# The first graph convolution of a GNN kernel: one subtraction per turn moved up in VectorE's order

## The chip, the cores and the metric

The kernel runs on one core of one Trainium2 chip. Its time is the device time of one execution in microseconds (us). The kernel before the change took 4081.02 us, the median of 3 runs (4072.3 to 4092.36).

The engines have these names in the rows: PE is TensorE (PEld its weight loads), DVE is VectorE, ACT is ScalarE, POOL is GpSimd, SP is SyncE, which here only issues transfers.

## The reference

Four graph networks follow each other over one graph of 3125 nodes with 64 features and 100,000 edges; each adds to its input and normalizes. The change touches the second one, and of its four transformer convolutions the first:

```python
q, k, v = h @ Wq + bq, h @ Wk + bk, h @ Wv + bv
logits = jnp.sum(q[dst] * k[src], axis=-1) / jnp.sqrt(d)
m = jax.ops.segment_max(logits, dst, num_segments=n)
e = jnp.exp(logits - m[dst])
s = jax.ops.segment_sum(e, dst, num_segments=n)
agg = jax.ops.segment_sum((e / s[dst])[:, None] * v[src], dst, num_segments=n)
h = relu(layernorm(agg + h @ Ws + bs))
```

Between two nodes there can be no edge, one or several. The kernel works densely: for every pair (node, source) it holds the number of edges between them, adds the logarithm of this number to the score, and takes a softmax over all 3125 sources. A pair without an edge gets a value so low that its exponential is zero.

## The kernel before

The program is a row of phases with a barrier between them: setup, messages of the first network, its nodes (`node_phase`), four convolutions (`conv_phase` with l = 0 to 3), and the phases of the third and fourth network. Each engine has its own instruction list in a phase, written out by hand; engines meet only through semaphores. An instruction list is worked off in the order in which it is written, so a wait holds up everything behind it on that engine.

In `conv_phase` a chunk is 128 target nodes, one per partition; there are NC = 25 chunks, and the loop's turn c carries several chunks in different stages of work. For l = 0 alone the logarithms of the counts must be made, and chunk k passes through these steps:

- POOL gathers two 128 x 3200 tables from a prefix sum over the edges, `logs` (line 991, into one of 3 buffers) and `before` (line 995, into one of 2 buffers). Each holds 1.6 MB. The gather into `logs` waits (lines 988 and 989) until the peaks of chunk k-3 have been taken and until the copy of chunk k-3 from the same buffer has been stored to memory. In POOL's list the two gathers of chunk k stand ahead of the root (lines 1236 and 1238) for the norm of chunk k-6.
- DVE subtracts `before` from `logs` (`vector_counts`, line 1006). This is the difference of the counts. It waits for both gathers (lines 1003 and 1004).
- ACT takes the logarithm in two halves (`scalar_logs`, line 1012), behind a wait for the difference.
- DVE makes the value of the empty pairs very low, in two halves (`vector_logs`, line 1018: the first and second evening).
- SP stores the finished 1.6 MB to memory for the three later convolutions (line 957), behind the second evening.
- DVE adds the scores that PE has put into PSUM and keeps the maxima, in four pieces (`vector_peak`, line 1100, peaks 0 to 3), and reduces them to one negative maximum (`vector_neg`, lines 1106 and 1109).
- ACT takes the exponential in two halves (line 1070), PE turns it in seven groups (line 1025), DVE copies groups 1, 3, 5 (line 1114) and ACT groups 0, 2, 4, 6 (line 1064) to SBUF, PE applies them to the values (line 1043) and folds the sums (line 1352).
- DVE joins (`join`, lines 1463 to 1470: denominator, sum plus skip term, statistics) and finishes (`finish`, lines 1475 to 1479) the chunk.

In turn c, DVE works on the peaks of chunk c+2, the evenings of c+3, the difference of c+4, the join of c-1 and the finish of c-2. PE's turn is: turn groups 0 to 2, `look(0)`, a wait for `read_back`, `look(1)`, apply groups 0 and 1, turn 3 and 4, apply 2, turn 5, apply 3, turn 6, `look(2)`, `look(3)`, fold, apply 4 to 6. `look(b)` makes the scores (lines 1312 and 1315) for peak b of chunk c+2. `read_back` is raised inside the join of the previous turn, at DVE's line 1467 between lines 1466 and 1468; the sums folded by PE and the scores of `look(1)` share a PSUM bank. ACT's turn is: group 0, the logarithm of chunk c+3, group 2, stage, exponential of c+1 first half, groups 4 and 6, second half, sums.

Of the kernel before, what the change touches and what calls it, by code (L numbers as in the profile page):

```python
# [1171 lines left out]
def conv_phase(nc, io, dram, keep, l):  # L1172

    with phase(nc, f"c{l}") as ph:
# [4 lines left out]
        sm = Softmax(nc, ph, dram, l, ring=3, buffers=3, unroll=3, ahead=2, counts=(l == 0), whole=False)  # L1179
# [214 lines left out]
        def _(dve):  # L1394
# [55 lines left out]
            def stage_steps(c, part):  # L1450

                if type(c) is int and c < 0:
                    return Steps(dve, dv, 0)
                return Steps(dve, dv, c * PER + (JOIN, JOIN + FINISH, PER + JOIN - SETTLE, JOIN + FINISH)[part])
# [4 lines left out]
            def join(c, i, s):  # L1459
                a, m = joined[:, i % 3, :], moments[:, i % 3, :]  # L1460
                dve.wait_ge(sm.ready, 1)
                dve.wait_ge(sm.exped, c * 2 + 2)
                s.do(dve.tensor_scalar(den[:, :], sm.parts[:, ds(c * 2, 1)], sm.parts[:, ds(c * 2 + 1, 1)], 1e-30, ALU.add, ALU.max))
                s.do(dve.reciprocal(den[:, :], den[:, :]))
                dve.wait_ge(sm.folded, c + 1)
                s.do(dve.scalar_tensor_tensor(a, pa[:, 3, 0:F], den[:, 0:1], chunk(res, c), ALU.mult, ALU.add))
                dve.sem_inc(read_back, 1)
                s.do(dve.bn_stats(stats[:, :], a))
                dve.sem_inc(halved, 1)
                dve.bn_aggr(m, stats[:, :]).then_inc(spread_known, 1)  # L1470

            def finish(c, i, s):
                a, m = joined[:, i % 3, :], moments[:, i % 3, :]
                dve.wait_ge(spread_known, c + 1)
                s.do(dve.scalar_tensor_tensor(a, a, m[:, 0:1], weights["gain"][:, :], ALU.subtract, ALU.mult))
                dve.wait_ge(rooted, c + 1)
                s.do(dve.scalar_tensor_tensor(a, a, rstd[i % 3][:, 0:1], weights["offset"][:, :], ALU.mult, ALU.add))
                if l < 3:
                    s.mark(dve.tensor_scalar(chunk(keep["h"], c), a, 0.0, None, ALU.max))
                    return  # L1480
                s.do(dve.scalar_tensor_tensor(scaled[:, :], a, 0.0, chunk(keep["x"], c), ALU.max, ALU.add))
                s.do(dve.bn_stats(last_stats[:, :], scaled[:, :]))
                dve.sem_inc(halved, 1)
                dve.bn_aggr(last_moments[:, :], last_stats[:, :]).then_inc(last_known, 1)

            def settle(c, s):
                dve.wait_ge(last_rooted, c + 1)
                dve.wait_ge(last_known, c + 1)
                s.mark(dve.tensor_scalar(chunk(keep["x"], c), scaled[:, :], last_moments[:, 0:1], last_rstd[:, 0:1], ALU.subtract, ALU.mult))

            def body(c, i, earlier):

                def peak(b):
                    if sm.has(c + 2):
                        sm.vector_peak(dve, c + 2, i + 2, b, of_pair, scored)

                def logs(hf):
                    if l == 0 and sm.has(c + 3):
                        sm.vector_logs(dve, c + 3, hf)

                sm.vector_odd(dve, c, 1)
                peak(0)
                sm.vector_odd(dve, c, 3)
                peak(1)
                logs(0)
                sm.vector_odd(dve, c, 5)
                if i > 1:
                    finish(earlier(2), i - 2, stage_steps(earlier(2), 0))
                peak(2)
                peak(3)  # L1510
                if sm.has(c + 2):
                    sm.vector_neg(dve, c + 2, i + 2)
                logs(1)
                if i:
                    join(earlier(1), i - 1, stage_steps(earlier(2), 1))
                if l == 3 and i > 1:
                    settle(earlier(2), stage_steps(earlier(2), 2))
                if l == 0 and sm.has(c + 4):
                    sm.vector_counts(dve, c + 4)

            loop(dve, body)
            finish(NC - 2, NC - 2, stage_steps(NC - 2, 0))
            join(NC - 1, NC - 1, stage_steps(NC - 2, 1))
# [1069 lines left out]
```

## Time and profile before

| | |
|---|---|
| time, median of 3 runs | 4081.02 us |
| the profiled execution's own time | 4093.13 us |
| its span | 4091.2 us |
| mean granted clock of TensorE, share of 2.4 GHz | 0.824 |
| DVE busy, share of the span | 73% |
| PE busy | 67% |

The span is the stretch from the first to the last instruction of the profiled execution; the program's own time is 1.9 us longer. Busy shares are over the whole program. The stage that the change touches is a small part of it: the turns of the first convolution that hold a difference run from 1388 us to 1724 us (turns 0 to 20).

### The profile page before, as it was taken

How to read it: one execution, taken by the hardware profiler on the slowest of the kernel's cores; microseconds unless marked ns; L12 is line 12 of the kernel's file. 1: busy time of each engine (PE TensorE's matmuls, PEld its weight loads, DVE VectorE, ACT ScalarE, POOL GpSimd, SP SyncE). 2: the span in 40 equal slices, each digit the busy share in tenths (PEclk: the TensorE clock that was granted, in tenths of full speed). 3: DMA queues.
4: the chain of work that ended last, by engine and by line, in shares of the span. 5: the costliest groups of instructions: out<-in, count | busy, mean ns of one | idle time of the engine just before them, and what ended most of it. 6: DMA issues, size and time to landing. Idle time of an engine off the chain costs nothing. (4 is left out here: it accounts for less than half of the span.)

```text
span 4091.2 us, 61566 instructions
## 1 busy us (share of the span) xinstructions
PE 2758.8 (67%) x19291; PEld 2006.4 (49%) x19291; DVE 2985.5 (73%) x5285; ACT 1280.3 (31%) x2134; POOL 1958.2 (48%) x2041
## 2 busy tenths in 40 slices
PE   1355555555544677799999999816767576776397
PEld 1233333333322445456666666505656566665265
DVE  8477777777623788867767677638777778786897
ACT  0111111111111567645545555401111111111386
POOL 6677777777751133300000101277777777770300
PEclk9877777777756688899999999857777787787698
DMA  5377777777721688634244244234555555552253
GB/s 205 75 170 177 171 171 165 169 175 171 163 59 54 262 310 304 265 139 153 108 159 156 101 166 156 66 73 104 115 118 114 118 113 119 113 121 47 93 201 116
DMA packets 737114, 596.91 MB, mean 146 GB/s; under 512 B 486017, under 2 KB 676286, under 8 KB 713462
## 3 DMA queue, kind: packets, MB, share of 16 engines
q1 hardware_dynamic: 463588, 389.89, 34.2%
q0 software_dynamic: 62080, 138.85, 11.8%
q10 hardware_dynamic: 211282, 66.03, 6.7%
q8 instruction: 97, 1.59, 0.2%
q14 instruction: 67, 0.55, 0.0%
HBM read 393.96 MB, written 200.61 MB: 145 GB/s over the span
## 5 line engine op out<-in xcount | busy, mean ns | idle before, releaser
L523 POOL DMA_INDIRECT ms_got_s<-table_src,ms_st_src x782 | 797.1, 1019 | 247.8 <-issue 234.8
L1043 PE MATMUL c_pa<-c_esT,c_v 128*64 128x128 f32 (+1 forms) x5000 | 403.2, 288 | 78.2 <-DVE c_esT L1114 61.3
L1100 DVE CUSTOM_DVE_ANT_0 c_xs<-c_pa,c_logs 128x1024 f32<-128x1024 f32 (+1 forms) x400 | 379.5, 967 | 89.7 <-PE c_pa L1315 45.4
L2088 PE MATMUL sh_pin<-ident,sh_term 128*128 128x128 f32 x3200 | 417.5, 298 | 33.7 <-DVEq L2004 33.7
L2088 PEld LDWEIGHTS sh_pin<-ident,sh_term 128*128 128x128 f32 x3200 | 414.8, 215 | 35.7 <-DVEq L2004 35.7
L1236 POOL TENSOR_SCALAR c_variance<-c_moments 128x1 f32<-128x1 f32 x100 | 77.8, 778 | 682.9 <-DVE c_moments L1470 682.8
L1043 PEld LDWEIGHTS c_pa<-c_esT,c_v 128*64 128x64 f32 (+1 forms) x5000 | 279.3, 139 | 219.3 <-issue 120.0
L1025 PE MATMUL c_pa<-ident,c_xs 128*128 128x128 f32 x2500 | 376.8, 290 | 3.7 <-DVE c_res L1424 2.9
L1312 PE MATMUL c_pa<-c_kT,c_q_st 64*128 64x512 f32 (+1 forms) x800 | 345.0, 546 | 31.1 <-DVE c_peaks L1100 30.1
L653 PE MATMUL ms_pc<-ms_hot_l,ms_hot_x 128*125 128x256 bf16 (+1 forms) x1408 | 198.5, 299 | 207.4 <-DVE ms_hot_l L557 207.4
L653 PEld LDWEIGHTS ms_pc<-ms_hot_l,ms_hot_x 128*125 128x125 bf16 x1408 | 163.2, 172 | 335.5 <-issue 335.2
L1315 PE MATMUL c_pa<-c_kT,c_q_st 64*128 64x512 f32 x600 | 326.5, 646 | 0.0
L1025 PEld LDWEIGHTS c_pa<-ident,c_xs 128*128 128x128 f32 x2500 | 281.9, 145 | 76.0 <-issue 75.1
L1070 ACT ACTIVATE c_xs<-c_xs,c_neg 128x1536 f32<-128x1536 f32 x200 | 317.8, 1589 | 0.5
L574 DVE TENSOR_TENSOR ms_sums<-ms_pc,ms_sums 125x256 f32<-125x256 f32 x704 | 297.4, 422 | 27.7 <-DVE ms_run_max L598 9.6
L1064 ACT ACTIVATE c_esT<-c_pa 128x512 f32<-128x512 f32 (+1 forms) x400 | 204.2, 514 | 315.7 <-PE c_pa L1025 314.9
L1114 DVE COPY c_esT<-c_pa 128x512 f32<-128x512 f32 x300 | 206.3, 688 | 116.3 <-PE c_pa L1025 111.4
L1906 POOL DMA_INDIRECT sh_got_s<-sheaf_src,sg_st_src x254 | 247.0, 973 | 77.4 <-issue 77.1
L1906 POOL DMA_INDIRECT sh_got_s<-sheaf_src,sh_st_src x248 | 246.6, 995 | 75.6 <-issue 75.3
L2104 PE MATMUL sh_pout<-ident,sh_run 128*128 128x128 f32 x400 | 84.9, 351 | 230.5 <-ACT sh_out_t L2167 230.5
L1312 PEld LDWEIGHTS c_pa<-c_kT,c_q_st 64*128 64x128 f32 x800 | 135.3, 192 | 171.0 <-issue 141.3
L2019 DVE TENSOR_TENSOR_SCAN sh_run<-sh_cont,sh_run,sh_pin 128x512 f32<-128x512 f32 x100 | 128.0, 1280 | 110.0 <-PE sh_pin L2088 106.3
(387 smaller groups left out, 5530.6 us busy)
## 6 DMA issues: line engine op xcount, KB each, us to landing
c_logs<-logs SPq DMA_DIRECT2D x75, 1562.5 KB
prefix<-ms_sums SPq DMA_DIRECT2D x44, 1792.0 KB
logs<-c_logs SPq DMA_DIRECT2D x25, 1562.5 KB, 9.9
at_logs<-logs SPq DMA_DIRECT2D x25, 1562.5 KB
runs<-ms_out_t ACTq DMA_DIRECT2D x200, 128.0 KB
sh_cont<-cont SPq DMA_DIRECT2D x100, 256.0 KB
sums<-sh_out_t ACTq DMA_DIRECT2D x100, 256.0 KB
ms_seq<-in_dst_seq SPq DMA_DIRECT2D x200, 64.1 KB, 2.5
```

What stands on the lines that cost most here:

```text
L523: pool.indirect_dma_start(got_s[u][:, i, q, :], None, dram["table_src"], bass.IndirectOffsetOnAxis(st_src[u][:, i, q:q + 1].bitcast(U32), ...
L574: dve.tensor_tensor(sums[u][:, at:at + 2, :], pc[j % 4][0:ND5 * HI, 2 * g:2 * g + 2, :], base.to_broadcast([ND5 * HI, 2, LOW]), ALU.add).t ...
L653: ins = pe.matmul(pc[j % 4][0:ND5 * HI, i:end, :], hot_x[k % 2][:, 4 * h + i, 0:ND5 * HI], hot_l[k % 2][:, 4 * h + i, :].rearrange("p (o n ...
L1025: ins = pe.transpose(self.pa[0:m, 4 + g % 3, P * j:P * j + P], self.xs[i % self.ring][:, P * k:P * k + m], ident)
L1043: ins = pe.matmul(self.pa[lo:lo + F, 7, 0:P], self.v[0:m, k, :], self.esT[0:m, k, :], start=(k < 2), stop=(k >= NC - 2), tile_position=(0, ...
L1070: act.activation(part, part, ACT.Exp, bias=self.neg[i % self.unroll][:, 0:1], accum_out=self.parts[:, ds(c * 2 + h, 1)]).then_inc(self.exp ...
L1100: dve.tensor_tensor_reduce(xs[:, lo:lo + m], scores(b, lo, m), logs[:, lo:lo + m], 1.0, -3e38, ALU.add, ALU.max, self.peaks[:, b:b + 1]).t ...
L1114: dve.tensor_copy(to, of).then_inc(self.odd, 1)
L1312: ins = pe.matmul(pa[:, 2 * (b % 2), 0:min(m, SW)], q[0:F, :], kT[0:F, lo:lo + min(m, SW)], start=True, stop=True, tile_position=(0, 0))
L1315: ins = pe.matmul(pa[:, 2 * (b % 2) + 1, 0:m - SW], q[F:P, :], kT[F:P, lo + SW:lo + m], start=True, stop=True, tile_position=(F, 0))
L1906: pool.indirect_dma_start(got_s[r][:, 4 * i + k, :], None, dram["sheaf_src"], bass.IndirectOffsetOnAxis(st_src[u][:, i, k:k + 1].bitcast(U ...
L2088: ins = pe.matmul(pin[j % 2][:, P * (i % 4):P * (i % 4) + P], term[:, 4 * i + 2 * k:4 * i + 2 * k + 2, :].rearrange("p t f -> p (t f)"), k ...
```

## The change

In DVE's turn of the first convolution, `vector_counts` of chunk c+4 moves from the last place of the turn to the place behind `vector_neg`, ahead of the second evening `logs(1)` and of the join. Nothing is added or removed.

```diff
                 peak(3)
                 if sm.has(c + 2):
                     sm.vector_neg(dve, c + 2, i + 2)
+                if l == 0 and sm.has(c + 4):
+                    sm.vector_counts(dve, c + 4)
                 logs(1)
                 if i:
                     join(earlier(1), i - 1, stage_steps(earlier(2), 1))
                 if l == 3 and i > 1:
                     settle(earlier(2), stage_steps(earlier(2), 2))
-                if l == 0 and sm.has(c + 4):
-                    sm.vector_counts(dve, c + 4)
```

It applies to turns 0 to 20 (chunk c+4 exists), 21 instructions in all. The lists of PE, ACT, POOL and SP are the same.

The end of turn 1 on DVE, before (L1109 is the negative maximum of chunk 3, L1018 the second evening of chunk 4, L1463 to L1470 the join of chunk 0, L1006 the difference of chunk 5, L1114 the first copy of turn 2):

```order
L1109 TENSOR_SCALAR c0_neg0<-c0_neg0 128x1
L1018 SCALAR_TENSOR_TENSOR c0_logs1<-c0_logs1 128x1589
L1463 TENSOR_SCALAR c0_den<-c0_parts 128x1
L1464 RECIPROCAL c0_den<-c0_den 128x1
L1466 SCALAR_TENSOR_TENSOR c0_joined<-c0_pa,c0_den,c0_res 128x64
L1468 BN_STATS c0_stats<-c0_joined 128x6
L1470 BN_AGGR c0_moments<-c0_stats 128x2
L1006 TENSOR_TENSOR c0_logs2<-c0_logs2,c0_before1 128x3125
L1114 COPY c0_esT<-c0_pa 128x512
```

The same place on DVE with the change:

```order
L1109 TENSOR_SCALAR c0_neg0<-c0_neg0 128x1
L1006 TENSOR_TENSOR c0_logs2<-c0_logs2,c0_before1 128x3125
L1018 SCALAR_TENSOR_TENSOR c0_logs1<-c0_logs1 128x1589
L1463 TENSOR_SCALAR c0_den<-c0_parts 128x1
L1464 RECIPROCAL c0_den<-c0_den 128x1
L1466 SCALAR_TENSOR_TENSOR c0_joined<-c0_pa,c0_den,c0_res 128x64
L1468 BN_STATS c0_stats<-c0_joined 128x6
L1470 BN_AGGR c0_moments<-c0_stats 128x2
L1114 COPY c0_esT<-c0_pa 128x512
```

L1006 has passed six instructions: the second evening and the five of the join. The wait for the two gathers now stands ahead of these six.

At the end of turn 0 there is no join yet. The difference of the two lists on DVE (the neg, the difference of chunk 4, the second evening of chunk 3, the first copy of turn 1):

```order
 L1106 TENSOR_REDUCE c_neg<-c_peaks 128x1
 L1109 TENSOR_SCALAR c_neg<-c_neg 128x1
+L1006 TENSOR_TENSOR c_logs<-c_logs,c_before 128x3125
 L1018 SCALAR_TENSOR_TENSOR c_logs<-c_logs 128x1589
+L1114 COPY c_esT<-c_pa 128x512
+L1096 ISA
```

Here L1006 passes the evening alone. In every turn the instruction that follows the moved one is now the second evening, and the turn ends with the join.

## Rows read from the trace of the kernel before

**Rows 1.** The page: busy us, share of the span and instructions of each engine.

```profile
PE 2758.8 (67%) x19291; PEld 2006.4 (49%) x19291; DVE 2985.5 (73%) x5285; ACT 1280.3 (31%) x2134; POOL 1958.2 (48%) x2041
```

**Rows 2.** Stretches: turns 1 to 20 together, then three single turns.

```profile
core 0: us, PE busy (x) PEld busy (x) DVE busy (x) ACT busy (x) POOL busy (x), PEclk, DMA share, GB/s
1401.20:1724.20 323.00, 248.19 (x1820) 158.56 (x1820) 285.12 (x478) 222.59 (x280) 120.61 (x77) 0.88 0.80 305
1514.56:1529.67 15.11, 10.90 (x91) 6.97 (x91) 14.25 (x25) 11.01 (x14) 5.95 (x5) 1.00 0.83 332
1529.67:1546.80 17.13, 13.75 (x91) 8.76 (x91) 14.34 (x25) 11.23 (x14) 6.26 (x5) 0.80 0.77 277
1546.80:1562.38 15.58, 12.22 (x91) 7.96 (x91) 14.25 (x26) 11.12 (x14) 6.28 (x5) 0.89 0.81 323
```

**Rows 3.** Waits in turns 1 to 20: who for whom, total us, times, longest.

```profile
ACT c_logs L1012 <- DVE c_logs L1006: 78.6, 20, 4.4
POOL c_logs L991 <- DMA logs<-c_logs: 57.8, 6, 13.4
DVE c_xs L1100 <- PE c_pa L1312: 17.0, 18, 2.0
DVE c_esT L1114 <- PE c_pa L1025: 10.2, 24, 1.0
```

**Rows 4.** DVE in order of time: start, us, instruction, idle before it.

```profile
1508.13 1.83 DVE L1018 SCALAR_TENSOR_TENSOR c_logs<-c_logs 128x1589 f32<-128x1589 f32 x1
...
1510.32 0.28 DVE L1466 SCALAR_TENSOR_TENSOR c_joined<-c_pa,c_den,c_res 128x64 f32<-128x64 f32 x1
...
1511.23 3.42 DVE L1006 TENSOR_TENSOR c_logs<-c_logs,c_before 128x3125 f32<-128x3125 f32 x1
...
1516.58 0.69 DVE L1114 COPY c_esT<-c_pa 128x512 f32<-128x512 f32 x1 [0.20 <-PE c_pa L1025]
...
1521.59 1.23 DVE L1100 CUSTOM_DVE_ANT_0 c_xs<-c_pa,c_logs 128x1024 f32<-128x1024 f32 x1 [0.16 <-PE c_pa L1312]
...
1523.25 1.81 DVE L1018 SCALAR_TENSOR_TENSOR c_logs<-c_logs 128x1589 f32<-128x1589 f32 x1
...
1526.33 3.42 DVE L1006 TENSOR_TENSOR c_logs<-c_logs,c_before 128x3125 f32<-128x3125 f32 x1
```

**Rows 5.** PE in order of time, around the same turn's start.

```profile
1510.72 0.69 PE L1312 MATMUL c_pa<-c_kT,c_q_st 64*128 64x512 f32 x1
...
1511.78 0.66 PE L1043 MATMUL c_pa<-c_esT,c_v 128*64 128x128 f32 x8
1515.30 0.66 PE L1043 MATMUL c_pa<-c_esT,c_v 128*64 128x128 f32 x8 [2.86 <-DVE c_esT L1114]
1515.89 1.09 PE L1025 MATMUL c_pa<-ident,c_xs 128*128 128x128 f32 x8
1518.30 0.66 PE L1043 MATMUL c_pa<-c_esT,c_v 128*64 128x128 f32 x8 [1.32 <-ACT c_esT L1064]
```

**Rows 6.** POOL in order of time: gathers of three turns.

```profile
1412.18 0.94 POOL L991 DMA_INDIRECT c_logs<-prefix,upto  x1 [13.37 <-DMA logs<-c_logs]
1413.42 3.81 POOL L995 DMA_INDIRECT c_before<-prefix,upto_before  x1 [0.30 <-issue]
...
1508.12 1.06 POOL L991 DMA_INDIRECT c_logs<-prefix,upto  x1 [8.34 <-DVE c_peaks L1100]
1509.49 1.30 POOL L995 DMA_INDIRECT c_before<-prefix,upto_before  x1 [0.30 <-issue]
...
1524.13 1.87 POOL L991 DMA_INDIRECT c_logs<-prefix,upto  x1 [8.75 <-DMA logs<-c_logs]
```

**Rows 7.** DVE in order of time, beside the first two rows of rows 6.

```profile
1413.01 3.42 DVE L1006 TENSOR_TENSOR c_logs<-c_logs,c_before 128x3125 f32<-128x3125 f32 x1
```

**Rows 8.** Line 995, turns 1 to 20: the gather into `before`, issue to landing.

```profile
DMA to landing us min/median/max: 12.6/14.4/15.7
```

**Rows 9.** Line 957, turns 1 to 20: the store, issue to landing.

```profile
DMA to landing us min/median/max: 5.2/13.2/14.3
```

## The prediction

> **What bounds the kernel now.** I read the page's busy line first. DVE is the busiest engine with 73% of the span, PE has 67% [rows 1], which says little of one stage. So I went to the stretch in which the moved instruction stands. Turns 1 to 20 of the first convolution take 323.0 us, 16.15 us each on the mean; DVE is busy for 285.1 us of them (88%), PE for 248.2 us, and the transfers use 80% of the DMA engines [rows 2]. DVE sets the pace, and DMA is not far behind. The single turns differ: 15.11 us where PE had its full clock (granted share 1.00, 2.4 GHz), 15.58 us at a share of 0.89 and 17.13 us at 0.80, where the clock was at its lower level (1.2 GHz) for part of the turn. DVE's busy time is the same in all three, 14.25 to 14.34 us, so the difference is DVE's waiting for PE.
>
> The view of waits says where. DVE waits 17.0 us for the scores of its later peaks and 10.2 us for turned groups; it never waits for a gather [rows 3]. These 27.2 us, less than 0.7% of the execution, are all that a better order on DVE could win while its instructions stay the same. ACT waits 78.6 us for the subtraction, 3.9 us in each turn. This is the wait which the change shortens. It matters only as far as DVE gets something earlier through ACT.
>
> **The change, part by part.** Nothing is added or taken away. In 21 turns a DVE instruction of 3.42 us [rows 4] passes the second evening (1.83 us) and, in 20 of them, the join. It thus starts 3.1 us earlier (1508.13 in place of 1511.23), and everything it passes ends 3.42 us later. Four things hang on this.
>
> (1) ACT's logarithm starts about 3.1 us earlier. Behind it stands ACT's copy of group 2, for which PE waits 1.32 us in the full-clock turn [rows 5]. That wait goes, and so the wait of 0.16 us for the third peak [rows 4] goes too. In turns with a slow PE this can take off more, about as much as PE waits there.
>
> (2) The join is later, and PE's `look(1)` waits for it. Before, line 1466 ended at 1510.60 and `look(1)` began at 1510.72 [rows 4, 5]. Now the join's line ends at 1514.02 and `look(1)` begins at 1514.14. `look(1)` takes 1.06 us until apply 0 (1510.72 to 1511.78), and that 0.59 us, the spacing of 1515.30 and 1515.89. So apply 1 can begin at 1515.79 and not at 1515.30, when DVE's copy released it. Before, `look(1)` and apply 0 ran beside the subtraction, and PE then sat idle for 2.86 us; now PE idles ahead of `look(1)` for 3.4 us, and the two pieces of work stand behind the pause. All later PE work is 0.49 us late, turned group 3 with it, for which DVE had waited 0.20 us already [rows 4]. The full-clock turn becomes 15.11 + 0.49 - 0.16 = 15.44 us.
>
> At the lower clock apply 0 and 1 take twice as long, some 0.5 us more, but PE no longer waits for ACT. I take +0.65 us for turns like that of 15.58 us, and +0.2 us for those like that of 17.13 us. With a third of the 20 turns of each kind, the sum is 20 x (0.33 + 0.65 + 0.2) / 3 = 8 us.
>
> (3) The clock. PE's clock is the stage's unsteady part: three turns of one kind of work have shares of 1.00, 0.89 and 0.80 [rows 2]. PE's pause ahead of the turn's work gets longer (3.4 us for 2.86 us) and nothing interrupts it. If all 20 turns became like the one of 17.13 us, that would be 20 x 17.13 - 323.0 = 20 us; if all had the full clock, 20 x 15.44 - 323.0 = -14 us. I take +4 us, because a longer pause speaks for more slow stretches.
>
> (4) The transfers. The gather into `before` was issued at 1509.49 and lands after 14.4 us on the median (12.6 to 15.7) [rows 6, 8], so at about 1523.9; the subtraction that needs it began at 1526.33. It would now want to begin at 1523.25, where the evening stood [rows 4]. The margin of 2.4 us turns into -0.6 us. That loss doesn't add up over turns, since a late subtraction gives the next gather the same time again; and one thing gives back: the store is issued 3.42 us later too, at 1513.4 and not at 1510.0, and leaves the gathers the DMA engines for longer.
>
> But the store has a next user. It lands 13.2 us after issue on the median (5.2 to 14.3) [rows 9], and POOL's next gather waits for it, already now in 6 turns [rows 3]: at 1524.13 it was released by the store, 0.9 us later than the peaks would have done it. A store issued at 1513.4 lands between 1518.6 and 1527.7. The three transfers of a turn together take from the first gather's issue at 1508.12 to about 1524 (1509.49 and the median of 14.4) [rows 6, 8], so I place it at 1524.5, an estimate. In a turn of 15.44 us the next peaks release the gather at 1508.12 + 15.44 = 1523.6: the store is about 1 us late. And this now costs more than 1 us. The gather then comes while the subtraction runs, and two rows show what happens then [rows 6, 7]: issued at 1413.42, 0.4 us into the subtraction of 1413.01, it took 3.81 us in place of 0.94 and ended 0.8 us behind the subtraction's end at 1416.43. Before, the gather met only the shorter evening: 1.87 us at 1524.13. So its transfer starts up to 3.4 us later and lands about 3 us behind the moment at which the next subtraction wants it. In turns of 16.3 us and more the store is in time. With 6 or 7 full-clock turns, some of which are lengthened by the stall of the one ahead, I count 4 stalls of 3 us, 12 us. The bounds are 0 (no store late) and 20 x 3 = 60 us.
>
> The gather that starts just ahead of the DVE instruction passes: at 1508.12, 0.01 us before the evening, it took 1.06 us, and the evening took 1.83 us against 1.81 us at 1523.25 [rows 4, 6]. So DVE loses nothing to a gather, and I count 0 here.
>
> The Trainium skill, State Buffer page ("SBUF — State Buffer"), section "SBUF: two separate sides", says of the port pair that VectorE and GpSimd share that whoever starts first has it for the whole instruction and the other fully blocks. For the gather behind the subtraction the trace agrees (3.81 us). By the same rule the subtraction would have to wait out a gather that began 0.01 us ahead of it, some 1.0 us in 20 turns, 20 us more; the evening's 1.83 us shows no such hold, and the sum goes by that.
>
> **The sum.** 8 + 4 + 12 = 24 us on the profiled execution's own 4093.13 us. That execution lies 12 us above the median of the runs, so I set the same difference on the median: 4081 + 24 = 4105 us. A measurement of this kernel can tell about 0.5%, 20 us, from no change, so the forecast lies just beyond it.
>
> **Rivals.** *PE path alone.* The stores land in time, since most turns are longer than 15.44 us and the gathers ahead of them go faster; what is left is (2), perhaps some of (3). For it: DVE has never waited for a gather in turns 1 to 20. Against it: 6 gathers already waited for a store. 8 us: 4089 us.
>
> *PE wakes.* Not slower than before: with `look(1)` in one piece with apply 0 and 1, and no wait for ACT inside, PE works without a break from 0.4 us before the turn's start to the third peak's scores; if the clock stays at its upper level there, every turn takes 15.44 us, -14 us: 4067 us. It decides when the mean turn falls under 16.15 us. For it: two waits of PE in the turn, 2.86 and 1.32 us, become one. Against it: that one is longer.
>
> *Transfers in a ring.* Each turn's late subtraction makes the evening, the store and so the gather after next late. A held gather in every second turn makes pairs of 15.4 and 18.5 us or more, and the slow-clock turns follow as before: 17.6 to 18.5 us a turn, 20 x 1.45 = 29 to 20 x 2.35 = 47 us; 4119 us in the middle, with the 8 us of (2) within it.
>
> *The position is without effect* (DVE takes what it took, PE's 0.49 us disappears in waits it has anyway): 4081 us, a part of the first rival's range.
>
> **How the numbers follow.** Forecast 0.38, its own range 4094 to 4115; PE path alone, no effect with it, 0.29; PE wakes 0.12; ring of transfers 0.21. The range 4067 to 4135 takes in the second rival's end and most of the last and leaves out about 0.2. Slower by over 0.5% (above 4101): 0.25 of the forecast, 0.02 of the first rival, 0.19 of the ring, 0.46. Faster by over 0.5% (under 4061): 0.06, half of PE wakes if there is more than I see. Within: 0.48.
>
> **What would show it.** In the profile of the changed kernel: ACT's wait for line 1006 falls from 3.9 us a turn to about 1 us; PE's long wait moves from apply (line 1043) to the scores (lines 1312, 1315), released by DVE's line 1467; DVE's wait ahead of line 1114 grows from 0.2 to 0.7 us in a full-clock turn. DVE's idle time ahead of line 1006, none now, shows the stalls on the gathers: 12 us if I am right, 0 by the first rival, over 30 us by the ring. POOL's line 991 shows spans over 3 us where it is held. The granted clock of turns 1 to 20, 0.88 now, tells (3). I am wrong if DVE waits nowhere longer and the turns are shorter than 16.15 us, or if the stage is unchanged and another stage moved, since no other list differs.

## The result: 1.2% slower, twice the loss forecast

| | before | changed |
|---|---|---|
| time, median | 4086.44 us (4 runs) | 4138.86 us (4 runs) |
| ratio, 95% interval | | 1.0119 (1.0096 to 1.0143) |
| the profiled execution's own time | 4093.13 us | 4123.43 us |
| turns 1 to 20 of the first convolution | 323.0 us | 358.2 us |

One of the changed kernel's four runs, 4326.74 us, was disturbed and is left out of the ratio. The changed kernel is 49 us slower by the ratio (52 us by the medians); 24 us were forecast, and the measured 4138.86 us lies outside the range of 4067 to 4135. The profiled executions are 30 us apart; the one of before was on the long side of its kernel's runs, and the one of the changed kernel the shortest. Turns 1 to 20 are 35.2 us longer in these two profiles and the executions 30.3 us, so the rest of the program was 4.9 us shorter, 4.3 of them behind turn 20. A second profile of the changed kernel (below) shows 364.9 us for the turns, 41.9 us more than before.

The changed kernel's stretches: turns 1 to 20, one turn without a stall on a gather, one with a stall (columns as in [rows 2]):

```profile
core 0: us, PE busy (x) PEld busy (x) DVE busy (x) ACT busy (x) POOL busy (x), PEclk, DMA share, GB/s
1400.70:1758.90 358.20, 249.22 (x1810) 160.40 (x1812) 284.14 (x479) 228.09 (x281) 95.97 (x76) 0.82 0.73 270
1452.41:1469.30 16.89, 12.29 (x93) 7.71 (x91) 14.22 (x25) 11.35 (x15) 4.76 (x4) 0.90 0.78 288
1486.10:1506.10 20.00, 12.31 (x93) 8.11 (x91) 14.36 (x26) 11.43 (x15) 5.46 (x4) 0.76 0.84 322
```

DVE's busy time is that of before within 1 us (284.1 for 285.1 us). All of the loss is waiting, and it stands in the view of waits of the same turns:

```profile
PE c_pa L1312 <- DVEq L1467: 108.2, 20, 8.2
POOL c_logs L991 <- DMA logs<-c_logs: 94.1, 8, 12.8
ACT c_logs L1012 <- DVE c_logs L1006: 59.3, 20, 5.8
DVE c_esT L1114 <- PE c_pa L1025: 45.4, 20, 2.8
DVE c_logs L1006 <- DMA c_before<-prefix,upto_before: 17.3, 7, 3.5
```

Against [rows 3]: DVE's wait for turned groups (L1114) went from 10.2 to 45.4 us, its wait of 17.0 us for the scores of the third peak is gone, and 17.3 us of waiting for the gather ahead of the subtraction are new. The wait for groups grew by 35.2 us, and 35.2 - 17.0 + 17.3 = 35.5 us, close to the 35.2 us by which the stage grew. ACT waits 19 us less than before for the subtraction; what DVE gains by it is the 17.0 us, and the losses are larger.

The first loss in a turn without a stall. PE:

```profile
1446.72 0.59 PE L1312 MATMUL c_pa<-c_kT,c_q_st 64*128 64x512 f32 x1
...
1451.91 1.15 PE L1312 MATMUL c_pa<-c_kT,c_q_st 64*128 64x512 f32 x1 [4.60 <-DVEq L1467]
...
1452.86 1.06 PE L1312 MATMUL c_pa<-c_kT,c_q_st 64*128 64x512 f32 x1
...
1453.86 1.84 PE L1043 MATMUL c_pa<-c_esT,c_v 128*64 128x128 f32 x16
1455.63 1.09 PE L1025 MATMUL c_pa<-ident,c_xs 128*128 128x128 f32 x8
```

and DVE's copy of group 3, which waits for it:

```profile
1456.32 0.69 DVE L1114 COPY c_esT<-c_pa 128x512 f32<-128x512 f32 x1 [2.11 <-PE c_pa L1025]
```

PE stood still for 4.60 us until the join, and behind that pause `look(1)` and both apply groups ran at the lower clock (granted share 0.52 and 0.56 in the two parts, 1.00 in the 5.91 us before): 1451.91 to 1455.63, 3.72 us. In [rows 5] the same pieces have spacings of 1.06, 0.59 and 0.59 us, 2.24 us.

The second loss: POOL's gathers,

```profile
1480.72 3.39 POOL L991 DMA_INDIRECT c_logs<-prefix,upto  x1 [10.36 <-DMA logs<-c_logs]
1484.41 1.30 POOL L995 DMA_INDIRECT c_before<-prefix,upto_before  x1 [0.31 <-issue]
```

and the subtractions on DVE: the one ahead, the one that held the gather and the one that waited for it:

```profile
1462.89 3.42 DVE L1006 TENSOR_TENSOR c_logs<-c_logs,c_before 128x3125 f32<-128x3125 f32 x1
...
1479.75 3.42 DVE L1006 TENSOR_TENSOR c_logs<-c_logs,c_before 128x3125 f32<-128x3125 f32 x1
...
1499.67 3.42 DVE L1006 TENSOR_TENSOR c_logs<-c_logs,c_before 128x3125 f32<-128x3125 f32 x1 [3.03 <-DMA c_before<-prefix,upto_before]
```

The store let the gather go at 1480.72, 0.97 us into the subtraction. It took 3.39 us and ended 0.94 us behind the subtraction's end (1483.17). One turn later DVE stands still for 3.03 us.

A gather need not be 1 us late for this. POOL and DVE in a later turn:

```profile
1588.83 4.30 POOL L991 DMA_INDIRECT c_logs<-prefix,upto  x1 [9.84 <-DVE c_peaks L1100]
```

```profile
1588.77 3.42 DVE L1006 TENSOR_TENSOR c_logs<-c_logs,c_before 128x3125 f32<-128x3125 f32 x1
```

This gather began 0.06 us behind the start of the subtraction and took 4.30 us; where one began 0.02 us ahead of it (1462.87), it took 1.06 us. So a delay of less than 0.1 us made one of 3.2 us. In turns 1 to 20 six first gathers were held, five by the subtraction and one by the evening, and six of the 7 stalls (2.0 to 3.5 us) stand one turn behind them. The seventh, 0.47 us in turn 1, follows a turn in which only the second gather was held. The view names the peaks and not the store as what released the gather of 1588.83; the store issued at 1576.7 landed 11.3 us later, at 1588.0, and the gather of 1480.72 also began 0.7 us behind its store's landing (1468.1 and 11.9 us). So the store fits, but the view doesn't show it.

### The profile page after: what moved, and what is told of

Read it like the earlier page. It is cut to its first block and busy times, and to the rows that moved or that the text cites. A ratio compares the mean times of both kernels' runs of the same rounds, so it can differ in the third digit from the quotient of the medians.

```text
span 4121.6 us, 61566 instructions
## 1 busy us (share of the span) xinstructions
PE 2769.3 (67%) x19291; PEld 2013.2 (49%) x19291; DVE 2984.2 (72%) x5285; ACT 1284.0 (31%) x2134; POOL 1930.7 (47%) x2041
## 5 line engine op out<-in xcount | busy, mean ns | idle before, releaser
L1312 PE MATMUL c_pa<-c_kT,c_q_st 64*128 64x512 f32 (+1 forms) x800 | 358.6, 563 | 140.0 <-DVEq L1467 109.8
L1025 PE MATMUL c_pa<-ident,c_xs 128*128 128x128 f32 x2500 | 366.2, 285 | 3.7 <-DVE c_res L1424 2.9
L1236 POOL TENSOR_SCALAR c_variance<-c_moments 128x1 f32<-128x1 f32 x100 | 22.6, 226 | 718.6 <-DVE c_moments L1470 718.6
L1315 PE MATMUL c_pa<-c_kT,c_q_st 64*128 64x512 f32 x600 | 340.2, 669 | 0.0
L1114 DVE COPY c_esT<-c_pa 128x512 f32<-128x512 f32 x300 | 205.6, 685 | 153.0 <-PE c_pa L1025 148.4
## 6 DMA issues: line engine op xcount, KB each, us to landing
logs<-c_logs SPq DMA_DIRECT2D x25, 1562.5 KB, 11.3
```

The lines of the kernel that those rows point to most:

```text
L1025: ins = pe.transpose(self.pa[0:m, 4 + g % 3, P * j:P * j + P], self.xs[i % self.ring][:, P * k:P * k + m], ident)
L1312: ins = pe.matmul(pa[:, 2 * (b % 2), 0:min(m, SW)], q[0:F, :], kT[0:F, lo:lo + min(m, SW)], start=True, stop=True, tile_position=(0, 0))
L1315: ins = pe.matmul(pa[:, 2 * (b % 2) + 1, 0:m - SW], q[F:P, :], kT[F:P, lo + SW:lo + m], start=True, stop=True, tile_position=(F, 0))
```

## The experiments

Theory: two causes. (A) The late join makes a longer pause on PE, and the work that used to stand ahead of it now runs behind it at the low clock. (B) The late store and the held gather make the subtraction wait. Rivals: one of the two alone; PE is late by the order whatever its clock; the late store alone makes (B), without any hold.

The diffs are shortened. `neg`, `logs(1)`, `join` and `counts` stand for DVE's calls in the first convolution, the other convolutions keep their order, and the extra transposes stand in turns 1 to 20 only. Each experiment says whether it starts from the changed order (`neg`, `counts`, `logs(1)`, `join`) or from that of before (`neg`, `logs(1)`, `join`, `counts`).

**The join early, the subtraction still ahead of the evening.** From the changed order:

```diff
 neg
+join
 counts
 logs(1)
-join
```

> Order behind the peaks: neg, join, difference, second evening. The subtraction still stands ahead of the evening (the store stays 3.4 us and more late), but the join is early again. Theory of two causes (TensorE's late look(1) at the low clock costs 18 us in DVE's wait for turned groups, late gathers cost 17 us ahead of the subtraction): the wait of line 1114 falls back to about 10 us, the idle ahead of line 1006 stays at 10 to 17 us, time +5 to +15 us on before. Rival, all of the loss comes from the transfers: +30 to +50 us as in the changed kernel. Rival, all of it comes from the late join: 0 or faster by up to 10 us.

Ratio 1.0111 (1.0096 to 1.0127), 4132.52 us. DVE's waits in turns 1 to 20, which took 364.9 us:

```profile
DVE c_logs L1006 <- DMA c_before<-prefix,upto_before: 43.3, 13, 5.2
DVE c_esT L1114 <- PE c_pa L1025: 19.8, 20, 1.1
DVE c_xs L1100 <- PE c_pa L1312: 5.6, 12, 0.8
```

PE's own wait there, ahead of apply 1:

```profile
PE c_pa L1043 <- DVE c_esT L1114: 105.3, 20, 8.4
```

The time is what "all of the loss comes from the transfers" expected, but the rows say otherwise. (A) is gone: PE costs DVE 25.4 us, and 27.2 us before. PE's pause is not: 105.3 us in 20 turns, and 108.2 us in the changed kernel. But `look(1)` and apply 0 now stand ahead of it, and DVE's longest wait for group 3 is 1.1 us and not 2.8. What counts is the work behind the pause. (B) grew from 17 to 43 us. My expectation of 5 to 15 us took the two as independent; they hide each other. When PE doesn't lengthen the turn, the next turn asks for its gather earlier, and the store of the turn ahead is late more often: 12 held first gathers for 6, 13 stalls for 7.

**The join late, the store early.** From the order of before:

```diff
 neg
 logs(1)
+counts
 join
-counts
```

> Order behind the peaks: neg, second evening, difference, join. The subtraction passes the join alone; the store is issued as early as before, and the gathers meet only the short evening. Theory of two causes: DVE's wait for turned group 3 (line 1114) stays at about 45 us over the turns, no idle time ahead of line 1006, stage +18 us, time +15 to +22 us on before. Rival transfers alone: within 5 us of before. Rival join alone: +35 to +50 us, as the changed kernel.

Ratio 1.0056 (1.0043 to 1.007), 4106.79 us, 341.1 us for the turns. DVE's waits there:

```profile
DVE c_esT L1114 <- PE c_pa L1025: 45.0, 20, 2.8
DVE c_xs L1100 <- PE c_pa L1312: 0.9, 1, 0.9
```

No wait for a gather. (A) alone costs 0.56%, 23 us (21 us by the medians).

**The changed order with a small store.** The change of what the later convolutions load is not shown in the diff:

```diff
-sp.dma_start(self.logs_d[c], self.logs[c % n][:, 0:N])
+sp.dma_start(self.logs_d[c][:, 0:64], self.logs[c % n][:, 0:64])
```

> The changed order, but the store of the logarithms writes 64 of 3125 columns, and the three later convolutions load rows of the prefix table in place of them (the masks of those are then not the reference's). No gather waits long for a store. Theory of two causes: idle ahead of line 1006 falls from 17 us to under 3 us, line 1114's wait stays near 45 us, time about 17 us under the changed kernel (+15 to +35 us on before). Rival, the lock of the shared port by itself makes gathers late: idle ahead of line 1006 stays over 8 us. Rival, PE's path needs no store: same time as the changed kernel if the stalls only hide PE's lateness.

Ratio 1.0059 (1.0044 to 1.0075), 4109.56 us. It is 29 us under the changed kernel, where I expected 17. DVE never waits ahead of the subtraction, and its wait for turned groups is 48.5 us. The subtraction still holds each second gather (2.90 us), and no stall follows. Here the gathers also have less traffic beside them, but the changed kernel, with the full store, shows the same: the second gather of 1447.36 took 2.90 us, and the subtraction of 1462.89 (above) waited for nothing. In a turn of this length the hold of the second gather alone makes no stall; the late first gather is needed.

**Filling PE's pause, changed order.**

```diff
 look(0)
+pe.wait_ge(sm.summed, c + 1)
+for j in range(24): pe.transpose(pa[:, 7, ...], ident, ident)
 if i:
     pe.wait_ge(read_back, c)
 look(1)
```

> The changed order, with 24 extra 128x128 transposes of the identity on PE between look(0) and the wait for read_back, in the pause of 4.6 us (PE result bank 7, unused columns, behind the wait for the sums). If PE's low clock behind the pause makes the loss of 18 us: granted clock of turns 1 to 20 over 0.95, DVE's wait for line 1114 falls from 2.3 us to about 0.7 us a turn as I first computed for the full clock, time about 30 us under the changed kernel, +5 to +20 us on before. Rival, the order alone makes PE late whatever the clock: the wait stays over 2 us. Rival, the fillers themselves run over the join at the low clock and make look(1) later: slower than the changed kernel.

Ratio 1.012 (1.0102 to 1.0139), 4135.15 us: my forecast of 30 us less fell. The granted clock of turns 1 to 20 rose to 0.91 only: 24 transposes take 2.8 us and the pause was longer; in a turn with a stall PE stood idle for another 6.60 us behind them. But DVE's waits changed places:

```profile
DVE c_logs L1006 <- DMA c_before<-prefix,upto_before: 38.3, 10, 5.0
DVE c_esT L1114 <- PE c_pa L1025: 30.9, 20, 2.8
```

Nine turns had a wait of 0.4 to 0.6 us for group 3, the others 1.8 to 2.8 us; what PE won, the gathers took, as in the first experiment. The stage is 365.0 us in this profile.

**Filling PE's pause, order of before.** 18 transposes between `look(1)` and apply 0:

```diff
 look(1)
+pe.wait_ge(sm.summed, c + 1)
+for j in range(18): pe.transpose(pa[:, 7, ...], ident, ident)
 apply(0)
```

> The order of before, with 18 extra transposes on PE between look(1) and apply 0, where PE otherwise pauses 2.9 us until DVE's first copy. If the low clock behind that pause makes the turns of 15.6 and 17.1 us, nearly all turns take about 15.1 to 15.4 us: stage 10 to 20 us shorter, time -10 to -20 us on before. Rival, the transfers set a floor: DVE then begins to wait ahead of line 1006 (its gathers had 1 to 4 us of margin) and the gain is under 8 us. Rival, the clock doesn't follow the pause: same time and same clock of 0.88.

Ratio 0.9965 (0.9953 to 0.9978), 4074.31 us: faster than both kernels, and 13 us under the median of 4086.93 us for before in the same comparison.

```profile
1403.40:1706.00 302.60, 259.05 (x2170) 176.75 (x2170) 284.31 (x478) 220.05 (x280) 117.72 (x77) 1.00 0.85 325
```

The granted clock is 1.00 for all 20 turns, and all but one of them take 15.1 us. So the pause set the clock, and the clock made the turns of 15.6 and 17.1 us in [rows 2]. DVE doesn't wait for a gather at 15.1 us a turn, so the rival of a floor by the transfers fell.

**The join alone moved up, nothing else.** From the order of before:

```diff
 neg
+join
 logs(1)
-join
 counts
```

> The order of before with the join alone moved up, ahead of the second evening: neg, join, second evening, difference. The subtraction stays last, the store is issued 1.4 us later. look(1) is released 1.8 us earlier than before, so PE waits less for it but longer for DVE's first copy. Theory: no idle ahead of line 1006 or under 5 us, PE as before: within 8 us of before. Rival, a store 1.4 us later is enough to start the ring of held gathers: +15 us or more.

Ratio 1.0003 (0.9993 to 1.0013): no change. A store that is 1.4 us later starts no ring. The turns took 316.6 us in this profile and 323.0 us in that of before, at the same time of the whole kernel, so a difference of some 6 us in these turns between two profiles says little.

**Four logarithm buffers, changed order.**

```diff
-ring=3, buffers=3, unroll=3, ...
+ring=3, buffers=4 if l == 0 else 3, unroll=3, ...
```

> The changed order with four logarithm buffers in place of three in the first convolution. A gather then waits for the store of four chunks ago, which has long landed, and may be issued a turn earlier. Theory of two causes that hide each other: no idle ahead of line 1006, line 1114's wait 45 to 50 us: time +18 to +24 us on before, as the two kernels in which only the join was late. Rival, the lock of the port alone delays the gathers: idle ahead of line 1006 stays over 10 us and the time over +30 us.

Ratio 1.0052 (1.0039 to 1.0065), 4108.3 us, 337.7 us for the turns; no idle ahead of the subtraction, and

```profile
DVE c_esT L1114 <- PE c_pa L1025: 42.8, 20, 2.5
```

This agrees with the join-late kernel from the other side: (B) away, with nothing left out of the computation, leaves (A), 21 us. Against 4136.44 us for the changed kernel (below), (B) is worth 28 us. The fourth buffer takes away the late store and the hold together: both gathers of a turn are now issued around the first peak, away from the subtraction, and take 1.07 and 0.95 us. Which of the two matters, the experiment after next shows.

**Both causes away, small store.**

> The changed order with both causes taken away: the store of 64 columns (the later convolutions load rows of the prefix table, so their masks are not the reference's) and 36 extra transposes on PE in the pause ahead of look(1). Theory: DVE waits 0.5 us a turn for turned group 3 as at the full clock and never for gathers; a turn takes 15.3 to 15.5 us, stage 14 us shorter than before, time -8 to -16 us on before. Rival, PE is late by the order itself: line 1114's wait stays over 2 us a turn and the time is +15 us or more. Rival, 36 transposes outlast the pause: look(1) starts later than the join's end and turns take over 16 us.

The edits are those of the small store and 36 transposes in the pause. Ratio 0.9974 (0.9965 to 0.9983), 4076.61 us. Nearly all turns take 15.25 us, the clock is 0.99.

**A subtraction with one input.**

```diff
-dve.tensor_tensor(logs[:, 0:N], logs[:, 0:N], self.before[c % 2][:, 0:N], ALU.subtract)
+dve.tensor_reduce(self.reduced[:, c:c + 1], logs[:, 0:N], AX.X, ALU.max)
```

> The changed order, with the subtraction replaced by a maximum over the same 3125 columns of the gathered table (one SBUF input instead of two, one result column; the subtraction is left out, so the masks count too many edges). Its duration should be 3.3 to 3.4 us, its place, its waits, gathers and stores are the same. If the hold of the gather by a two-input DVE instruction is what starts the ring, POOL's line 991 takes 1 us even where it comes during the reduction, the idle ahead of DVE's line 1007 falls under 8 us from 17 us or more, and the time is 10 us or more under the changed kernel. Rival, the late store is enough: gathers are not held, but still start late and the idle stays over 12 us, time as the changed kernel's.

Ratio 1.0074 (1.0051 to 1.0098), 4115.56 us, 21 us less than the changed kernel of the same comparison. The subtraction is left out, so the result is not the reference's. The lines are one higher here. POOL's gathers:

```profile
1481.39 1.06 POOL L992 DMA_INDIRECT c_logs<-prefix,upto  x1 [10.64 <-DMA logs<-c_logs]
1482.76 0.95 POOL L996 DMA_INDIRECT c_before<-prefix,upto_before  x1 [0.30 <-issue]
```

DVE beside them, and DVE's wait in all turns:

```profile
1480.17 3.41 DVE L1007 TENSOR_REDUCE c_reduced<-c_logs 128x1 f32<-128x3125 f32 x1
```

```profile
DVE c_reduced L1007 <- DMA c_before<-prefix,upto_before: 5.6, 7, 2.6
```

The reduction has the subtraction's place and length (3.41 us), and the gather was again let go by the store in the middle of it, yet took 1.06 us. The stalls fall from 17.3 and 21.0 us in the two profiles of the changed kernel to 5.6 us. So the hold makes most of (B), and the late store alone the rest; the rival without a hold falls. The Trainium skill ("SBUF — State Buffer", section "SBUF: two separate sides") says that a VectorE instruction with two SBUF inputs contends with a GpSimd instruction that reads SBUF, and that one with at most one SBUF input, outside the two-port modes, does not. The trace agrees, 3.39 us beside two inputs and 1.06 us beside one; the gather reads its row numbers from the tile `upto`. The page also tells of a probe in which `tensor_tensor` did not stall a DMA. Here a gather was held beside one, for the 3.39 us, and the measurement decides.

**The join early and four buffers.** The first experiment's order with four buffers:

> The order neg, join, difference, second evening (which cost 46 us with three buffers, 43 us of it idle ahead of line 1006), with four logarithm buffers. Both causes are gone, since the join is early and no gather waits for a store: turns of 15.1 to 17.2 us as before, time within 8 us of before. Rival, the subtraction's place costs something of its own (the gather into `before` is held by it each turn): +10 us or more.

Ratio 0.9996 (0.9985 to 1.0008), 316.0 us for the turns. The same order that cost 1.1% with three buffers costs nothing with four. It says nothing on the rival in my expectation, since no second gather is issued during the subtraction any more.

Its rows answer another question. The reduction above not only reads one input, it also writes one column in place of 3125. Here a gather falls into a peak, which reads one input from SBUF (`logs`; the scores come from PSUM) and writes 1024 columns to SBUF:

```profile
1431.74 1.07 POOL L991 DMA_INDIRECT c_logs<-prefix,upto  x1 [0.19 <-issue]
```

```profile
1431.63 1.21 DVE L1100 CUSTOM_DVE_ANT_0 c_xs<-c_pa,c_logs 128x1024 f32<-128x1024 f32 x1
```

It began 0.11 us behind the peak's start and ended at 1432.81, 0.03 us before the peak's end. So a long write alone holds no gather.

**Four buffers and the filled pause.** The changed order, four buffers, 36 transposes in the pause:

> The changed order, four buffers and 36 extra transposes in PE's pause, nothing left out. Theory: turns of 15.3 us as in the kernel with the small store, DVE waits 0.5 us for group 3 and never for gathers, time -8 to -14 us on before, and 3 to 5 us slower than the order of before with extra transposes, whose turns take 15.11 us. Rival, contention of the gathers with the full store makes DVE wait: time +5 us or more.

Ratio 0.9973 (0.9961 to 0.9985), 4077.64 us. One turn:

```profile
1498.70:1513.94 15.24, 14.74 (x129) 10.91 (x127) 14.20 (x25) 11.22 (x15) 2.81 (x4) 1.00 0.82 321
```

and in it DVE's copy of group 3:

```profile
1500.97 0.69 DVE L1114 COPY c_esT<-c_pa 128x512 f32<-128x512 f32 x1 [0.48 <-PE c_pa L1025]
```

With both causes away, the changed order takes 15.24 us a turn, 0.13 us more than the 15.11 us in the filled order of before. At the full clock the wait is 0.48 us and not over 2 us: PE was not late by the order alone.

**The changed kernel again.**

> The changed kernel again, for a second profile: the first profiled execution took 4123 us, two others 4139 us. If the difference lies in how often the ring of held gathers turns, this profile has more than 7 stalls ahead of line 1006 (17 us in all before) where its time is near 4139 us, with line 1114's wait no longer than 45 us. Rival, the difference lies outside the stage: same 7 stalls at another time.

Ratio 1.0126 (1.0103 to 1.015), 4136.44 us; the profiled execution took 4129.84 us.

```profile
1399.70:1764.60 364.90, 254.92 (x1810) 164.80 (x1812) 284.29 (x479) 228.24 (x282) 100.39 (x76) 0.80 0.72 265
```

Its waits:

```profile
DVE c_esT L1114 <- PE c_pa L1025: 48.1, 20, 2.8
DVE c_logs L1006 <- DMA c_before<-prefix,upto_before: 21.0, 8, 3.5
```

8 stalls for 7, and 6.7 us more in the turns for 6.4 us more in the execution. The wait for group 3 was 48.1 us, not the 45 us at most that I expected. The difference between these two executions lies in the stage; how far the unprofiled ones, 6 to 13 us longer, have more stalls, no profile shows.

## Why the prediction was wrong, step by step

The forecast had the two paths right and both prices too low: the late join with its clock was put at 12 us and alone costs 21 to 23, the late gathers were put at 12 us and cost 28 more.

**What bounds the stage** held: DVE's busy time stayed, and everything that changed is its waiting.

**Step (1), ACT's earlier logarithm**, held. DVE's wait for the third peak's scores went from 17.0 us to nothing. ACT's wait fell less than I wrote (59.3 us, not about 20): 17.3 us of it are DVE's stalls ahead of the subtraction, and the 2.1 us a turn that are left are still twice the forecast.

**Step (2), the late join**, had the right mechanism and, at the full clock, nearly the right size: a wait of 0.7 us for group 3 was forecast, 0.48 us measured, and a turn of 15.44 against 15.24 us. What failed is the sentence on the lower clock, "apply 0 and 1 take twice as long, some 0.5 us more". `look(1)` stands behind the pause as well, so 2.24 us of work is stretched to 3.72, and the waits were 1.9 to 2.8 us in all turns but the first.

**Step (3), the clock**, was sized +4 us, with +20 us as its bound. It failed because it priced only a few more slow turns. In the changed kernel no turn without a stall had the full clock: their granted shares are 0.79 to 0.91, and they took 16.8 to 17.6 us. Together (2) and (3) were put at 12 us; alone they cost 23 us (join late) and 21 us (four buffers). The pause is also longer than the 3.4 us that I worked out, 4.60 us in the turn above: PE reaches it earlier. `look(0)` began 0.17 us behind the start of DVE's instruction behind `neg` (1446.18 and 1446.01) and not 1.47 us (1509.60 and 1508.13 before), and the wait of 1.32 us for ACT is no longer there.

**Step (4), the transfers**, had the right chain: a late store, a gather held by the subtraction, a stall of 2.0 to 3.5 us one turn later. What failed is the sentence "In turns of 16.3 us and more the store is in time". It rests on 16.4 us from one first gather to the next that the store lets go (1508.12 to 1524.5); the gather of 1480.72 came 17.8 us behind the one of 1462.87, though the two subtractions beside them are 16.86 us apart. All five gathers held by the subtraction came 17.3 to 18.7 us behind the one ahead, with 16.9 to 17.5 us between the subtractions. I had counted my 4 stalls from full-clock turns of 15.44 us, and none of the five is one. So it was in part luck that 4 stalls of 3 us come as near as they do to the 7 of 2.5 us and 8 of 2.6 us in the two profiles. The full cost, 28 us, is more than the stalls (17 to 21 us): a turn with a stall also has a longer pause on PE and a lower clock (0.76 for 0.90 above), and DVE's wait for groups is 45.4 and 48.1 us in the two profiles, 42.8 us with four buffers. I put 12 us.

**The sum** added (A) and (B) as if independent. They are not: (A) alone costs 21 to 23 us, (B) alone 45 us (the join early), both together 49 to 52 us. PE's lateness hides part of the gathers' lateness. The rival of the ring of transfers, 17.6 to 18.5 us a turn, was the nearest: 358.2 / 20 = 17.9 and 364.9 / 20 = 18.2 us. I gave it 0.21, and the measured time lies above even its upper end of 47 us. *PE path alone* fell by the 17.3 us of stalls. *PE wakes* fell: its argument that two pauses become one spoke for the slow side.

## What to carry to other kernels

An instruction that waits for nothing in its old place is not free to stand earlier: ask what it pushes back, whether another engine's pause grows by that, and what work then moves from ahead of the pause to behind it, where the clock may be low. Before you move a VectorE instruction with two SBUF inputs, look at which GpSimd transfers are issued while it runs, whether 0.1 us decides if they come ahead of it, and at how much margin their users have. Where a pause of PE is short and comes each turn, a few useless transposes in it can pay: here 18 a turn gave 0.35%.

## What the runs showed of the hardware that I had not expected

TensorE's clock followed a pause of 2.9 us: with it the granted share in 20 turns was 0.88, with 18 transposes in it 1.00, everything else the same. Not each such pause is followed by the lower clock: the turn of 15.11 us in [rows 2], with the pause of 2.86 us at its start ([rows 5]), had a share of 1.00.

The hold went one way only where the traces show it, in the changed kernel too: at 1445.99 a gather began 0.02 us ahead of the subtraction and took 1.06 us, and the subtraction took 3.43 us, its usual length.

The evening, whose operands are also two reads of SBUF, holds a gather as the subtraction does. These two rows are POOL's and DVE's in turn 1 of the changed kernel:

```profile
1412.35 2.57 POOL L991 DMA_INDIRECT c_logs<-prefix,upto  x1 [12.46 <-DMA logs<-c_logs]
```

```profile
1412.30 1.81 DVE L1018 SCALAR_TENSOR_TENSOR c_logs<-c_logs 128x1589 f32<-128x1589 f32 x1
```

It came 0.05 us behind the start of the evening and ended 0.8 us behind its end. A gather that is already held gets through between two such instructions: that of 1480.72 ended at 1484.11, though the evening had begun at 1483.08, at the end of the subtraction.
